# Time mixing: the output products in other PSUM banks, copied by ScalarE and added to the residual by GpSimd

### What is the reference?

```python
def _L1_attn_ref(x, time_w, time_mix_k, time_mix_v, time_mix_r, Wk, Wv, Wr, Wo):
    xx = jnp.pad(x, ((0, 0), (1, 0), (0, 0)))[:, :-1]
    xk = x * time_mix_k + xx * (1.0 - time_mix_k)
    xv = x * time_mix_v + xx * (1.0 - time_mix_v)
    xr = x * time_mix_r + xx * (1.0 - time_mix_r)
    k = jnp.exp(jnp.clip(xk @ Wk, -60.0, 30.0))
    v = xv @ Wv
    r = xr @ Wr
    sum_k = jnp.cumsum(k, axis=1)
    kv = k * v
    W = jnp.where(d >= 0, time_w[...], 0.0)
    wkv = jnp.einsum('tu,buc->btc', W, kv)
    rwkv = jax.nn.sigmoid(r) * wkv / sum_k
    return rwkv @ Wo

h = h + _L1_attn_ref(_layernorm(h, axis=-1), ...)
```

### Which lines change?

The four output products of a step go to the banks of the turned rows (`TB`), at column 256. ScalarE copies them at the end of its step into `t_oc`, which has two slots, and GpSimd adds the copy to the residual one step later. VectorE no longer adds. The waits on `added` of PE are replaced by waits on `copied` and `rows_out`.

```diff
--- before.py
+++ after.py
@@ -1518,7 +1518,7 @@
             QUADS = P // 2
             W = 2 * T
             s = signals(k=1, vr=1, clipped=1, k_exp=1, kv_made=1, k_sum=1, v_out=1, r_exp=1, den=1, inv=1, turned=1, rows_out=1,
-                        wkv=1, rwkv=1, out=1, added=1)
+                        wkv=1, rwkv=1, out=1, copied=1, added=1)
 
             with ExitStack() as ctx:
                 kc = sbuf(ctx, "t_kc", [128, 2, T])
@@ -1532,9 +1532,10 @@
                 rw = sbuf(ctx, "t_rw", [128, 2, 2, T])
                 kt = sbuf(ctx, "t_kt", [128, 2, 2, 128])
                 kr = sbuf(ctx, "t_kr", [2 * K0, 2, 128])
+                oc = sbuf(ctx, "t_oc", [128, 2, 2, T])
                 restart = sbuf(ctx, "t_restart", [128, W])
                 KB, VRB, TB, WB = 0, 2, 4, 6
-                OUTC = T
+                OUTC = 2 * 128
                 ones_set = plain("t_ones_set")
 
                 def pair(S, p):
@@ -1550,11 +1551,21 @@
                         nc.gpsimd.memset(restart[:, :], 1.0).then_inc(ones_set, 1)
                         pool.wait_ge(ones_set, 1)
                         nc.gpsimd.memset(restart[:, 0:T + 1:T], 0.0).then_inc(ones_set, 1)
+
+                        def add_out(S):
+                            pool.wait_ge(s["copied"].sem, s["copied"].at(S))
+                            got = resid[:, S * W:S * W + W].rearrange("c (p t) -> c p t", p=2)
+                            nc.gpsimd.tensor_tensor(got, oc[:, S % 2, :, :], got, ALU.add).then_inc(s["added"].sem, 1)
+
                         for S in range(QUADS):
                             pool.wait_ge(s["v_out"].sem, s["v_out"].at(S))
                             pool.wait_ge(s["k_exp"].sem, s["k_exp"].at(S))
                             pool.wait_ge(s["turned"].sem, s["turned"].at(S - 2))
                             nc.gpsimd.tensor_tensor(kv[:, S % 2, :, :], vv[:, :, :], kk[:, S % 2, :, :], ALU.mult).then_inc(s["kv_made"].sem, 1)
+                            if S >= 2:
+                                add_out(S - 2)
+                        add_out(QUADS - 2)
+                        add_out(QUADS - 1)
 
                     @block.tensor
                     def _(pe):
@@ -1574,6 +1585,7 @@
                         def turn(S):
                             pe.wait_ge(s["kv_made"].sem, s["kv_made"].at(S))
                             pe.wait_ge(s["rows_out"].sem, s["rows_out"].at(S - 1))
+                            pe.wait_ge(s["copied"].sem, s["copied"].at(S - 2))
                             u = S % 2
                             for b in range(2):
                                 nc.tensor.transpose(bank[TB + b][:, 0:128], kv[:, u, b, 0:128], table("eye"))
@@ -1593,17 +1605,19 @@
                                 mix_in(VRB, 0, 1, S + 1)
                                 mix_in(VRB, T, 2, S + 1).then_inc(s["vr"].sem, 1)
                             if 2 in stages:
+                                if 1 not in stages:
+                                    pe.wait_ge(s["copied"].sem, s["copied"].at(S - 2))
                                 pe.wait_ge(s["rwkv"].sem, s["rwkv"].at(S - 1))
-                                pe.wait_ge(s["added"].sem, s["added"].at(S - 2))
+                                if 1 in stages:
+                                    pe.wait_ge(s["rows_out"].sem, s["rows_out"].at(S))
                                 for b in range(2):
                                     for p in range(2):
-                                        mm = nc.tensor.matmul(bank[WB + p][half(b), OUTC:OUTC + T], w_o[half(p), :], rw[half(p), 1 - u, b, :],
+                                        mm = nc.tensor.matmul(bank[TB + p][half(b), OUTC:OUTC + T], w_o[half(p), :], rw[half(p), 1 - u, b, :],
                                                               start=True, stop=True)
                                 mm.then_inc(s["out"].sem, 1)
                             if 1 in stages:
                                 pe.wait_ge(s["rows_out"].sem, s["rows_out"].at(S))
                                 pe.wait_ge(s["rwkv"].sem, s["rwkv"].at(S - 1))
-                                pe.wait_ge(s["added"].sem, s["added"].at(S - 2))
                                 for b in range(2):
                                     for p in range(2):
                                         nc.tensor.matmul(bank[WB + b][half(p), 0:T], kt[:, u, b, half(p)], decay[:, 0:T],
@@ -1636,7 +1650,11 @@
                                 nc.scalar.copy(vv[:, :, :], psum[:, VRB:VRB + 2, 0:T]).then_inc(s["v_out"].sem, 1)
                                 act.wait_ge(s["den"].sem, s["den"].at(S))
                                 nc.scalar.activation(er[:, :, :], psum[:, VRB:VRB + 2, T:W], ACT.Exp, scale=-1.0).then_inc(s["r_exp"].sem, 1)
-                        straight(QUADS, body, 1)
+                            if 2 in stages:
+                                act.wait_ge(s["out"].sem, s["out"].at(S - 1))
+                                act.wait_ge(s["added"].sem, s["added"].at(S - 3))
+                                nc.scalar.copy(oc[:, 1 - u, :, :], psum[:, TB:TB + 2, OUTC:OUTC + T]).then_inc(s["copied"].sem, 1)
+                        straight(QUADS, body)
 
                     @block.vector
                     def _(dve):
@@ -1650,12 +1668,6 @@
                             if 1 in stages:
                                 dve.wait_ge(s["den"].sem, s["den"].at(S))
                                 nc.vector.reciprocal(di[:, :, :], dn[:, :, :]).then_inc(s["inv"].sem, 1)
-                            if 2 in stages:
-                                dve.wait_ge(s["out"].sem, s["out"].at(S - 1))
-                                if 1 in stages:
-                                    dve.wait_ge(s["wkv"].sem, s["wkv"].at(S))
-                                got = resid[:, (S - 1) * W:S * W].rearrange("c (p t) -> c p t", p=2)
-                                nc.vector.tensor_tensor(got, psum[:, WB:WB + 2, OUTC:OUTC + T], got, ALU.add).then_inc(s["added"].sem, 1)
                             if 1 in stages:
                                 dve.wait_ge(s["wkv"].sem, s["wkv"].at(S))
                                 dve.wait_ge(s["inv"].sem, s["inv"].at(S))
```

### Where does the old version spend its time?

How to read it: one execution, slowest core, us unless ns; L and a number is a source line. 1 busy time by engine, 2 the same in 40 slices (tenths; PEclk the granted TensorE clock), 3 DMA queues, 4 the chain that set the end, 5 groups by cost and what they waited for, 6 DMA issues and landing times. The chain is left out here.

```text
span 2337.9 us, 53219 instructions
## 1 busy us (share of the span) xinstructions
PE 2149.6 (92%) x21608; PEld 1107.1 (47%) x21608; DVE 1732.7 (74%) x2329; ACT 1265.0 (54%) x2409; POOL 288.7 (12%) x455
## 2 busy tenths in 40 slices
PE   5899999999999999888878999998999999999999
PEld 3356666666664333256525666665533333333332
DVE  0377777777774788569888888885688888777777
ACT  1655555555556566563376888887533333333332
POOL 0011111111110122111141111110000000000000
PEclk9999999999999999999999999999699999999999
DMA  8000000000000000000000000001000000000000
GB/s 277 1 2 2 2 2 2 2 2 2 2 2 1 1 1 2 1 2 3 2 1 2 2 2 2 2 2 44 1 5 9 5 9 9 9 5 9 9 5 13
DMA packets 10281, 26.81 MB, mean 11 GB/s; under 512 B 4920, under 2 KB 7992, under 8 KB 9016
## 3 DMA queue, kind: packets, MB, share of 16 engines
q1 hardware_dynamic: 7764, 21.62, 2.9%
q10 hardware_dynamic: 2276, 1.79, 0.3%
HBM read 18.62 MB, written 4.78 MB: 10 GB/s over the span
## 5 line engine op out<-in xcount | busy, mean ns | idle before, releaser
L1464 ACT ACTIVATE e_silu<-banks 128x984 f32<-128x984 f32 (+3 forms) x209 | 206.8, 990 | 428.1 <-PE banks L1402 426.1
L1504 DVE TENSOR_TENSOR e_prod<-banks,e_silu 128x984 f32<-128x984 f32 (+3 forms) x209 | 246.7, 1180 | 118.9 <-ACT e_silu L1464 110.7
L991 DVE TENSOR_TENSOR a_sc<-banks,const 128x1168 f32<-128x1168 f32 x128 | 175.4, 1371 | 149.4 <-PE banks L819 149.4
L1508 DVE TENSOR_TENSOR e_hg<-banks,e_prod 128x984 f32<-128x984 f32 (+3 forms) x209 | 246.9, 1181 | 8.3 <-PE banks L1417 1.1
L1402 PE MATMUL banks<-normed,e_w 64*128 64x492 f32 (+2 forms) x836 | 229.7, 626 | 2.6 <-PEq L180 2.6
L1427 PE MATMUL banks<-e_hg,e_w 128*64 128x492 f32 (+2 forms) x836 | 218.3, 601 | 0.7 <-DVE e_hg L1508 0.7
L1407 PE MATMUL banks<-normed,e_w 64*128 64x492 f32 (+2 forms) x836 | 209.0, 577 | 0.2 <-DVE e_prod L1504 0.2
L1899 ACT ACTIVATE s_pr<-s_pr,s_mx 128x128 f32<-128x128 f32 x512 | 156.6, 393 | 17.7 <-DVE s_mx L1960 17.7
L832 PE MATMUL banks<-a_sc,a_xt 128*64 128x292 f32 x1024 | 154.1, 421 | 0.8 <-ACT a_gs L932 0.8
L976 POOL TENSOR_TENSOR a_qn<-a_q,a_di 128x584 f32<-128x584 f32 x64 | 91.4, 1429 | 491.9 <-ACT a_di L926 491.9
L915 ACT ACTIVATE a_relu<-banks 128x584 f32<-128x584 f32 x128 | 84.1, 657 | 104.5 <-PE banks L788 101.4
(11 more groups left out here) (255 smaller groups left out, 4145.2 us busy)
## 6 DMA issues: line engine op xcount, KB each, us to landing
image<-in_x SPq DMA_DIRECT2D x4, 2048.0 KB, 19.6
out_h<-resid SPq DMA_DIRECT2D x18, 246.0 KB, 2.1
resid<-in_txt SPq DMA_DIRECT2D x1, 4096.0 KB, 42.6
e_w<-in_w SPq DMA_DIRECT2D x4, 340.0 KB, 5.6
w_tok<-in_wtok SPq DMA_DIRECT2D x2, 400.0 KB, 5.1
n_raw_pick<-in_const SPq DMA_DIRECT2D x1, 704.0 KB, 8.0
const<-in_const ACTq DMA_DIRECT2D x1, 701.0 KB
spare<-in_const ACTq DMA_DIRECT2D x1, 521.0 KB
```

The lines of the kernel that those rows point to most:

```text
L991: nc.vector.tensor_tensor(sc[:, ring, :, :], psum[:, SCB:SCB + 4, 0:W], table("causal")[:, 0:W].unsqueeze(1).broadcast_to([128, 4, W]), AL ...
L1464: nc.scalar.activation(silu[0:n, :, 0:w], psum[0:n, AB:AB + 2, 0:w], ACT.Silu).then_inc(s["silu"].sem, 1)
L1504: nc.vector.tensor_tensor(prod[0:n, :, 0:w], psum[0:n, BB:BB + 2, 0:w], silu[0:n, :, 0:w], ALU.mult).then_inc(s["product"].sem, 1)
L1508: nc.vector.tensor_tensor(hg[0:n, at % RING, :, 0:w], psum[0:n, SPB:SPB + 2, 0:w], prod[0:n, :, 0:w], ALU.mult).then_inc(s["gated"].sem, 1)
```

### What were the times without the change?

| | before |
|---|---|
| median of 3 runs | 2344.71 us |
| lowest and highest | 2340.47 and 2356.43 us |
| the profiled execution, its time | 2339.7 us |
| its span in the profile | 2337.9 us |
| PE busy, whole kernel | 2149.6 us (92%) |
| VectorE (DVE) busy | 1732.7 us (74%) |
| ScalarE (ACT) busy | 1265.0 us (54%) |
| GpSimd (POOL) busy | 288.7 us (12%) |
| mean granted clock | 0.978 |

### Faster or slower?

Change in run time: -0.30%.

| | before | after |
|---|---|---|
| median of 20 runs each | 2337.41 us | 2331.32 us |
| lowest and highest | 2331.83 and 2356.43 us | 2326.09 and 2339.36 us |
| ratio after to before | | 0.9970, 95% interval 0.9956 to 0.9984 |
| profiled execution, its time | 2339.7 us | 2332.21 us |
| its span | 2337.9 us | 2330.4 us |

The kernel became 0.3% faster, by 0.0030 x 2337.4 = 7.0 us (3.7 to 10.3). The median of before is lower here than the 2344.71 us of its first three runs; the comparison goes by the 20.

What follows compares the result with a forecast made beforehand. VectorE was taken to bound the time-mixing steps, with the PE, ScalarE and GpSimd loop equal at 3.79 us; 9.9 us less over 32 steps and 0.8 more at the end took 2344.7 to 2336 us, range 2328 to 2346.

Steps and rivals of the forecast that it cites:

- VectorE sets the pace: Time-mixing stage: VectorE was busy 119.00 of 120 us, PE 103.88 us, with a step of 4.10 us.
- the add costs VectorE 0.31 us per step: Time-mixing step: removing VectorE's residual add saves 0.31 us, start of add to start of t_rw, leaving about 3.79 us.
- the loop over PE, ScalarE and GpSimd would set in at 3.79 us: Time-mixing step: turn to projections' end 2.42 us, hand-over 0.06, t_vv copy to next turn 1.31; caps the gain at 0.31.
- ScalarE and GpSimd have room: Time-mixing step: ScalarE takes on a copy of 0.38 us and GpSimd an add of 0.80 us; both have the room.
- the end of the stage costs 0.8 us: End of time mixing: a copy and GpSimd add (0.38 + 0.80) replace one VectorE add (0.40), about 0.8 us more.
- The sum: Whole kernel: 32 x 0.31 = 9.9 us less, about 0.8 us more at stage end, net about 9 us less.
- The strongest way to the other side: Time mixing: SBUF sharing lengthens VectorE's work or waits delay the turn; 0.6 us more per step gives about 2355 us.

### Why was the prediction right on the outcome, and wrong on the size of a step?

The prediction was 2336 us, in a range of 2328 to 2346, about 9 us less than before, with 0.95 for within 1%. Measured were 2331.32 against 2337.41 us over 20 runs each, ratio 0.9970 (0.9956 to 0.9984). The direction was right, and so was that the change stays within 1%. The closeness of the number is in good part luck: the start of the sum, 2344.7 us, was 7.3 us above the median of 20 runs, and the range of 18 us would also have held if the change had done nothing.

**Main cause.** The kernel is faster because VectorE, which sets the pace of the 32 time-mixing steps, no longer adds the output to the residual. The step went from 4.11 to 3.98 us and the stage from 136.1 to 133.0 us. In the kernel before, with the add left on VectorE but cut to 4 of 146 columns and nothing moved to another engine, the step was 3.98 us too.

**That VectorE sets the pace: right, before and after.** It was busy 99% and then 97% of a steady stretch. With GpSimd's add cut to 4 of 146 columns of each pair the step stayed at 3.98 us, so that add does not hold it. With nothing changed but the place of the running sum in VectorE's order the step fell to 3.83 us, with all of the new copies and waits in it, so the other engines do not hold it at 3.98 either.

**That the add costs VectorE 0.31 us per step: the step that failed.** The prediction took the distance from the start of the add to the start of the t_rw product behind it. The t_rw product is VectorE's product of the decay matrix's result with the reciprocal. That distance is the add's price only if t_rw could have started where the add did. It could not: t_rw reads the result of the reciprocal ahead of the add. An operation that does not wait for the reciprocal starts 1.89 us after it, 0.08 us ahead of its end; the one that waits for it starts 2.06 us after. The add filled that gap, so taking it away gave 0.31 - 0.17 = 0.14 us; 0.13 were measured. Three kernels show it. With the add left on VectorE but cut to 0.10 us the step was 3.98 us, the same as with the add gone, and t_rw again stood at 2.06 us. With the add moved from in front of t_rw to behind it, the same work took 4.36 us a step and the kernel 2345.01 us, 1.0046 of before (1.0021 to 1.0071). With the running sum, which needs nothing from the reciprocal, put between reciprocal and t_rw in the changed kernel, the step fell to 3.83 us; that order also put t_rw between the running sum and the denominator that reads it, so the 0.15 us are not the wait for the reciprocal alone.

The Trainium skill, "VectorE: DVE Perf Modes", section "The DRAIN you can't avoid", says that the next operation does not start until the pipeline has emptied, and adds that one that is not held starts earlier. This case's traces agree with the addition: the add, which has no wait for the reciprocal, started 1.89 us behind its start and so 0.08 us ahead of its end. The start at 2.06 us, of an operation that waits for the reciprocal's result, is this case's own measurement.

**That the loop over PE, ScalarE and GpSimd would set in at 3.79 us: nearly right, but it was not reached.** The loop is: PE turns the k*v product and makes the next projections, ScalarE copies v, GpSimd multiplies k and v for the next turn. In the kernel with the running sum moved it does hold the step, at 3.83 us: 2.43 to the end of the projections (forecast 2.42), 0.06 of hand-over (forecast 0.06), and 1.34 from the copy to the next turn (forecast 1.31).

**That ScalarE and GpSimd have room: right.** The copy takes 0.40 us (forecast 0.38) and the add 0.80 us (forecast 0.80), and PE still waits for the k*v product ahead of the turn, 0.42 us, and not for the copy.

**That the end of the stage costs 0.8 us: right.** From the last t_rw product to the end of the last add it is 1.79 us before and 2.71 us after, 0.9 us more.

**The sum.** With the term as measured it reads 31 x 0.13 - 0.9 = 3.1 us less, where the prediction had 9.1. The 20-run comparison shows 7.0 us (3.7 to 10.3). In a second comparison on one chip, runs of mean granted clock 0.984 and of 0.985 were 3.7 us apart each. The rest goes with TensorE's granted clock outside the stage: in the first two traces, 20 us of a later, unchanged pass were granted 0.50 before and 0.81 after, but the unchanged stretch from the end of the stage to the last layer's first residual add took 568.0 and 563.6 us in two traces of the same changed kernel, and 565.6 to 589.1 us in three traces with VectorE's add in place, whole or cut. The clocks of the 20 runs before are on record for one of them alone, so how much of the 7.0 us they make is not shown, and why the clock differs from run to run is left open; no run here varied it on purpose.

**The strongest way to the other side,** that GpSimd's add lengthens VectorE's operations, did not happen in the changed kernel. The prediction had the add beside the t_rw product, the running sum and the denominator; in the step shown it runs from 1094.14 to 1094.95, beside the end of the reciprocal and the t_rw product, and meets the running sum for 0.06 us only. It is real, though. With the running sum moved to where the add runs, GpSimd's add took 1.34 us instead of 0.80, and the denominator 0.66 us instead of 0.46. Even there it did not set the step: with GpSimd's add cut to 4 of 146 columns the denominator was back at 0.45 us and the step stayed at 3.83. What the prediction missed is that the lengthening hangs on which operations meet.

### What carries over to other kernels?

The distance between two starts on a busy engine is the price of the first instruction only if the second needs nothing from the one in front of it; otherwise look up how late a dependent instruction starts elsewhere in the trace, and take that as the floor. Where an engine in program order sets the pace, try an independent instruction between each producer and its consumer before moving work to other engines: swapping two instructions was worth 0.15 us a step here, a little more than moving the whole add, until another loop held the step. For a change of some tenths of a per cent, take the difference from the stage in the traces and compare runs of equal granted clock, since runs of one unchanged kernel lay 25 us apart (2330.65 and 2355.83 us) with mean clocks of 0.986 and 0.971.

### What did the runs show of the hardware?

- On VectorE the instruction behind the reciprocal of 292 elements a partition (1.97 us) started 1.89 us after it without a wait, 2.06 us with a wait for its result.
- The same add of a PSUM result onto SBUF took 0.40 us right behind the reciprocal without a wait, and 0.45 us behind the t_rw product. The running sum took 0.70 us right behind the reciprocal and 0.76 us behind the t_rw product.
- A GpSimd add of 8 elements a partition took 0.20 us beside the reciprocal and 0.73 us when it met VectorE's running sum, whose two inputs both lie in SBUF; it ended when the running sum did. The full add took 0.80 us and 1.34 us. The k*v product on GpSimd, which runs beside the reciprocal (one input), had a median of 0.80 us in every kernel. The Trainium skill, "GPSIMD Engine Reference", section "Specifications", says that GpSimd shares its SBUF interfaces with VectorE and contends with instructions that have two SBUF inputs; these times agree with it.
- The contention went both ways: the denominator, also with two inputs in SBUF, took 0.66 us beside the full add and 0.45 us where the add was already over.
